# Five expert tiles planned two steps early in a retention and mixture-of-experts kernel, with another opening and shorter rank matmuls

## The chip, the cores and the metric

The kernel runs on one core of one Trainium2 chip. The metric is the device time of one execution in microseconds (us); lower is better. All tensors are float32. The engines are TensorE (PE, its weight loads PEld), VectorE (DVE), ScalarE (ACT), GpSimd (POOL) and SyncE (SP, which issues the plain DMAs).

## The reference

For x of 2 sequences by 1024 tokens by 128 features:

```python
x = x + attn(layernorm(x)); x = x + moe(layernorm(x))
# attn: 8 heads, D = 64, V = 128
q, k, v, g = h @ Wq.T, h @ Wk.T, h @ Wv.T, h @ Wg.T      # q and k are rotated
o = ((q @ k.T) * D**-0.5 * decay_h) @ v                  # causal, decay by head
o = normalise_per_head(o) * gn_weight + gn_bias
attn = (o * silu(g)) @ Wo.T
# moe: 8 experts, top 1, F = 512
e = argmax(z @ centroids.T)                              # one expert for each token
moe = z + relu((normalise(z) * ln_g[e] + ln_b[e]) @ W1[e] + b1[e]) @ W2[e] + b2[e]
```

How many of the 2048 tokens go to each expert is known only at run time.

## The kernel before

**Attention.** The time axis is cut into 8 chunks of 128 positions, both sequences together, so a chunk has 256 tokens. `step(n)` works on chunk n: scores, mask, `retain` (the output from the scores and from a running `state`), head statistics, `update_state`; beside it the projections of chunk n+1 and the tail of chunk n-1 (`turn_z`, the gate with silu(g), `project_out`, the second layer norm, logits, `choose`). `last_step` does this for chunk 7 and then chunk 7's own tail. A projection is three float32r matmuls on high and low parts (`split3`, L590); the low part of the weights, `w_lo`, is made at the start from `w_raw` minus its rounded copy `w_hi`.

**Routing.** The experts are served in tiles of 128 tokens. Each expert has its own region of 2048 rows in `bucket`, in device memory. Once `choose(n)` has the expert of chunk n's tokens, `rank_tokens` (L665) counts by two matmuls how many earlier tokens chose the same one, `place_tokens` (L969) makes of it a row number, and `to_bucket` (L350) writes the 256 rows there with two indirect DMAs. In step n this is done for chunk n-2; the last step does chunks 5 and 6, and chunk 7 follows. Only then DVE makes the plan (L1139 to L1152): which expert and which rows each slot has. There are 16 + 7 = 23 slots, enough for any split of the tokens.

**Slots.** For each slot SP loads 128 rows (`value_load` of the row number, then a DMA, L297 and L298), ACT copies the expert's weights into place (`fetch_weights`, L570), PE turns the rows (L841), runs the first layer (L850) and the second (L865), DVE does the elementwise work, POOL writes the result to the tokens' places (L439). Eight loads are in flight (`LOADS`).

**What sets the order.** Each engine runs its own instruction list, written out by hand, strictly in order, and waits on semaphores. Where PE has nothing to do at the end of the attention it runs `spare_matmuls` (L769) into a bank that nobody reads.

## Time and profile before

| what | value |
|---|---|
| median of 3 runs (lowest to highest) | 300.63 us (299.14 to 300.71) |
| the profiled execution | 300.44 us |
| its span, first to last instruction | 298.4 us |
| PE busy | 276.6 us (93%) |
| DVE busy | 226.8 us (76%) |
| POOL busy | 173.0 us (58%) |
| ACT busy | 163.0 us (55%) |
| SP DMAs of bucket rows | 23 of 132 KB, median 2.1 us from issue to landing |

All times below count from the start of the span, unless a time of the whole execution is meant; 2.04 us of the execution lie outside the span. The span has four stretches: the opening (0 to 24 us), the chunk steps (24 to 208), the last step and what follows it up to the first slot's first layer (208 to 247, "the drain"), and the slots (247 to the end). A busy share is a mean over stretches with different limits, so each stretch is read by itself. The engines' busy times do not say who waits for whom; for that, the timeline of one engine shows idle time in brackets with what ended it.

### The profile page before, as it was taken

To read this page: it belongs to the slowest core of one execution; us is meant where nothing else is said; L and a number is where in the kernel's file an instruction comes from. 1 tells how busy PE (TensorE), PEld (TensorE's weight loads), DVE (VectorE), ACT (ScalarE), POOL (GpSimd) and SP (SyncE) were. 2 spreads that over 40 slices of the span, in tenths; PEclk is the share of its full clock that TensorE was granted. 3 is DMA by queue.
4 is the path that set the end of the run, shared out by engine and by line. 5 is a ranking of instruction groups with operands and counts; after the bars stand their busy time and mean duration, and the time that the engine had idled before them with its cause. 6 is when DMAs were issued, how large, how long until landed. Compare 5 with 4: busy or idle time off the path is not lost.

```text
span 298.4 us, 7507 instructions
## 1 busy us (share of the span) xinstructions
PE 276.6 (93%) x2457; PEld 256.7 (86%) x2457; DVE 226.8 (76%) x786; ACT 163.0 (55%) x380; POOL 173.0 (58%) x198
## 2 busy tenths in 40 slices
PE   0799989999999999999999999999899898999990
PEld 0768978999998899899899989999898798999990
DVE  2589988887877796887869687877478718999990
ACT  3833485477349725854773495357465034666630
POOL 3064725851986397379729855972668711555552
PEclk9999999999999999999999999999999889999997
DMA  7999999999910001000000000010001023233300
GB/s 229 353 411 386 425 403 386 384 386 384 314 43 2 0 2 38 0 0 18 18 0 0 36 0 0 3 40 0 2 0 40 36 79 112 83 108 98 107 20 0
DMA packets 19212, 36.90 MB, mean 124 GB/s; under 512 B 2273, under 2 KB 8548, under 8 KB 18800
## 3 DMA queue, kind: packets, MB, share of 16 engines
q1 hardware_dynamic: 17680, 33.33, 31.5%
q0 software_dynamic: 1504, 3.22, 3.0%
q8 instruction: 15, 0.25, 0.3%
q14 instruction: 13, 0.11, 0.1%
HBM read 15.08 MB, written 21.92 MB: 124 GB/s over the span
## 4 chain that ended last, share of the span: by engine, by line
PE 68%; issue 11%; POOL 9%; DVE 3%; DMA 3%; ACT 3%; SPq 1%; POOLq 0%; DVEq 0%
PE bankU L715 10%; PE bankA L696 8%; POOL out L439 7%; PE bankU L710 5%; PE bankU L654 5%; PE bankA L679 2%; PE bankB L679 2%; PE bankB L724 2%; PE bankA L592 2%; PE bankC L724 2%; PE bankC L592 2%; PE bankA L594 2%; PE bankC L594 2%; PE bankC L593 2%; PE bankA L593 2%
## 5 line engine op out<-in xcount | busy, mean ns | idle before, releaser
L335 POOL TENSOR_TENSOR yT<-yT,sg 128x512 f32<-128x512 f32 x28 | 35.5, 1291 | 43.1 <-ACT yT L484 43.1
L467 ACT ACTIVATE z<-bankU,small 128x128 f32<-128x128 f32 x124 | 45.6, 488 | 26.8 <-POOL small L324 26.8
L319 POOL TENSOR_TENSOR small<-small,half_row 128x8 f32<-128x8 f32 (+3 forms) x34 | 41.6, 1224 | 23.7 <-DVE small L928 11.3
L439 POOL DMA_INDIRECT out<-sg,w_raw x23 | 22.3, 971 | 30.9 <-DVE sg L1188 30.6
L925 DVE BATCH_NORM_STATS2 st_u<-bankU 128x6 f32<-128x128 f32 x128 | 26.9, 282 | 14.4 <-PE bankU L715 14.4
L484 ACT ACTIVATE yT<-bankU,gn 128x256 f32<-128x256 f32 x64 | 30.1, 575 | 14.2 <-PE bankU L654 14.2
L715 PE MATMUL bankU<-v_sb,prob 128*128 128x128 f32 x256 | 32.6, 281 | 0.0
L715 PEld LDWEIGHTS bankU<-v_sb,prob 128*128 128x128 f32 x256 | 29.9, 191 | 1.8
L574 ACT ACTIVATE qkT<-w 128x512 f32 x23 | 14.5, 629 | 26.4 <-PE bankU L850 16.3
L329 POOL TENSOR_TENSOR rot_q<-rot_q,rot_sin 128x512 f32<-128x512 f32 x16 | 20.5, 1282 | 12.6 <-DVE rot_sin L919 12.6
L1176 DVE TENSOR_SCALAR sg<-bankU,b_cur 128x128 f32<-128x128 f32 x92 | 25.9, 343 | 1.6 <-PE bankU L850 0.7
L696 PE MATMUL bankA<-wo,yT 128*128 128x128 f32 x224 | 26.2, 275 | 0.0
L696 PEld LDWEIGHTS bankA<-wo,yT 128*128 128x128 f32 x224 | 25.6, 192 | 0.0
L850 PE MATMUL bankU<-sg,qkT 128*128 128x128 f32 x184 | 24.3, 275 | 0.6 <-DVE sg L1161 0.6
L865 PE MATMUL bankU<-v_sb,sg 128*128 128x128 f32 x184 | 24.2, 276 | 0.3 <-DVE sg L1176 0.3
L477 ACT ACTIVATE sg<-bankA 128x512 f32<-128x512 f32 (+1 forms) x8 | 4.8, 599 | 34.2 <-PE bankA L594 34.2
L850 PEld LDWEIGHTS bankU<-sg,qkT 128*128 128x128 f32 x184 | 22.4, 192 | 0.8 <-issue 0.8
L865 PEld LDWEIGHTS bankU<-v_sb,sg 128*128 128x128 f32 x184 | 22.3, 192 | 0.5 <-issue 0.5
L329 POOL TENSOR_TENSOR rot_k<-rot_k,rot_sin 128x512 f32<-128x512 f32 (+1 forms) x16 | 20.6, 1288 | 0.0
L353 POOL DMA_INDIRECT bucket<-rows,to_row x16 | 16.6, 1035 | 6.4 <-issue 3.9
L710 PE MATMUL bankU<-state,qkT 64*128 64x128 f32 x224 | 16.3, 284 | 0.8 <-issue 0.8
L772 PE MATMUL bankD<-cst 128*128 128x128 f32 x108 | 15.1, 299 | 1.3 <-DVE route L975 1.3
(216 smaller groups left out, 749.3 us busy)
## 6 DMA issues: line engine op xcount, KB each, us to landing
bucket<-fill SPq DMA_DIRECT2D x8, 2112.0 KB, 21.0
w<-in_w SPq DMA_DIRECT2D x2, 2048.0 KB, 21.5
w_raw<-bucket SPq DMA_DIRECT2D x23, 132.0 KB, 2.1
w_raw<-in_wqkvg SPq DMA_DIRECT2D x3, 512.0 KB, 4.7
cst<-in_constants SPq DMA_DIRECT2D x1, 1536.0 KB, 9.5
bucket<-fill SPq DMA_DIRECT2D x1, 924.0 KB, 20.9
x_all<-in_x SPq DMA_DIRECT2D x2, 384.0 KB, 7.5
cst<-in_constants SPq DMA_DIRECT2D x1, 768.0 KB, 6.3
```

The lines of the kernel that those rows point to most:

```text
L319: return pool.tensor_tensor(out_ap, in_ap, half_row[:, 0:in_ap.shape[1]], ALU.pow)
L329: pool.tensor_tensor(rotated(n, i), rotated(n, i), rot_sin[:, i % 2, :], ALU.add).then_inc(rot_add, 1)
L335: pool.tensor_tensor(y, y, sg[:, ds(n % 2, 1), 2 * j:2 * j + 2, :].rearrange("p a h n -> p (a h n)"), ALU.mult).then_inc(y_done, 1)
L439: pool.indirect_dma_start(out=out.rearrange("b t d -> (b t) d"), in_=eout[:, k % RING, :], in_offset=None, out_offset=bass.IndirectOffsetO ...
L467: a = act.activation(z[:, b, h * V:(h + 1) * V], bankU[b][h % 2][:, (h // 2) * V:(h // 2 + 1) * V], ACT.Identity, scale=rs_u[:, b, h:h + 1 ...
L484: a = act.activation(yT[:, h, :], bankU[j // 2][j % 2][:, (h % 2) * 256:(h % 2) * 256 + 256], ACT.Identity, scale=gn[:, 0, h:h + 1], bias= ...
L696: mm = pe.matmul(bankA[:, b * HID:(b + 1) * HID], yT[:, h, b * P:(b + 1) * P], wo[:, h, :], start=(h == 0), stop=(h == H - 1))
L710: pe.matmul(bankU[b][par][:, p * V:(p + 1) * V], qkT[hs, 2 * b, p * P:(p + 1) * P], state[hs, b, p * V:(p + 1) * V], start=p == 0, stop=Fa ...
L715: mm = pe.matmul(bankU[b][par][:, p * V:(p + 1) * V], prob[:, b, par, p * P:(p + 1) * P], v_sb[:, b, h * V:(h + 1) * V], start=not prev, s ...
L850: mm = pe.matmul(bankU[0][k % 2][:, c * P:(c + 1) * P], w1_cur[:, k % 2, c * P:(c + 1) * P], exT[:, k % 2, :], start=True, stop=True)
L865: mm = pe.matmul(bankU[1][k % 2][:, 0:HID], hidT[:, k % 2, c, :], w2_cur[:, k % RING, c * HID:(c + 1) * HID], start=(c == 0), stop=(c == F ...
L925: ins = eng.bn_stats(st_u[:, b, h, :], bankU[b][h % 2][:, (h // 2) * V:(h // 2 + 1) * V])
```

## The change

**Early tiles.** Chunks 0 to 5 have 1536 tokens. However they are split over 8 experts, at least 5 tiles are full (1536 - 8 x 127 is over 4 x 128). As soon as chunk 5's choices are known, at the start of the last step, `totals` counts the tokens of each expert and `plan_early` on DVE picks the first 5 full tiles (`EARLY`); SP loads their rows once chunk 5 is in `bucket`. ACT copies the weights of their experts into the old cosine table, PE turns, multiplies and multiplies again, ACT does the hidden layer, POOL adds `b2` to the rows, DVE adds up, POOL writes out. 18 slots are left (`LATE`); their plan leaves out what is done. 11 loads can be in flight.

**Opening.** The first chunk's x is one DMA, the weights come in four parts (512, 512, 1024, 1024 columns), each x chunk has its own wait, DVE normalises chunk 0 in place of ACT, ACT loads the silu table first, and POOL makes the low part of the value weights.

**Ranks.** `chosen`, `before` and the triangular and all-ones matrices are float32r, so a rank matmul is one pass and not two. The home row of a token's expert is added in `place_tokens` (two instructions, one for each sequence, in place of one), which now stands ahead of the fourth rotation.

```diff
+EARLY = NT - 2 * B - (E - 1)
+LATE = SLOTS - EARLY
-LOADS = 8
+LOADS = 11
+W_PARTS = (slice(0, 512), slice(512, 1024), slice(1024, 2048), slice(2048, 3072))
 # sync
+            sp.dma_start(x_all[:, :, 0, :], x_rows[:, :, 0, :]).then_inc(x_in_sem[0], 16)
+            for i, s in enumerate(W_PARTS):
+                sp.dma_start(w_raw[:, s], wqkvg_in[:, s]).then_inc(w_in[i], 16)
...
+            sp.wait_ge(early_plan, 1)
+            for b in range(B):
+                sp.wait_ge(pay_out[b], 16 * (NC - 2))
+            for g in range(EARLY):
+                load_rows(g)
             sp.wait_ge(plan_done, 1)
 # gpsimd
+            def early_rows(a):
...
+                e = pool.value_load(expert_i[0:1, a:a + 1], min_val=0, max_val=E - 1)
+                pool.wait_ge(e_in[a], 16)
+                pool.tensor_tensor(early_resid[:, a, :], erow[:, a, 0:HID], b2_rep[:, ds(e * HID, HID)],
+                                   ALU.add).then_inc(early_resid_done, 1)
             def last_step():
                 n = NC - 1
                 for j in range(4):
                     gate(n - 1, j)
+                rows_ready(n - 2)
+                to_bucket()
                 rstd_heads(n, 0)
                 rstd_heads(n, 1)
-                rows_ready(n - 2)
-                to_bucket()
+                for a in range(EARLY):
+                    early_rows(a)
                 rstd_tokens(n - 1)
...
+            pool.wait_ge(w_hi_done, 4)
+            pool.tensor_tensor(w_lo[:, values], w_raw[:, values], w_hi[:, values].bitcast(F32), ALU.subtract).then_inc(v_lo_done, 1)
 # scalar
+            def early_weights(a, e):
+                act.activation(early_w[:, 0, a, :], w1[:, ds(e * F, F)], ACT.Copy)
+                act.activation(early_b1[:, a, :], b1[:, ds(e * FC, FC)], ACT.Copy)
+                act.activation(early_w[:, 1, a, :], w2[:, :, :, :].rearrange("p e c d -> p (e c d)")[:, ds(e * F, F)],
+                               ACT.Copy).then_inc(early_w_done, 1)
...
             def last_step():
                 n = NC - 1
                 for j in range(4):
                     weigh_heads(n - 1, j)
+                act.wait_ge(early_plan, 1)
...
+                for a in range(EARLY):
+                    experts.append(act.value_load(expert_i[0:1, a:a + 1], min_val=0, max_val=E - 1))
+                for a in range(4):
+                    early_weights(a, experts[a])
                 normalise_heads(n, 0, range(H)).then_inc(z_done, 1)
                 copy_x2(n - 1, bankB)
                 normalise_heads(n, 1, range(0, H, 2)).then_inc(z_done, 1)
                 copy_logits(n - 1, bankB)
+                for a in range(4):
+                    early_input(a, experts[a])
                 for j in range(4):
                     weigh_heads(n, j)
+                for a in range(4, EARLY):
+                    early_weights(a, experts[a])
                 copy_x2(n, bankB)
                 copy_logits(n, bankB)
+                early_hidden(0)
+                early_input(4, experts[4])
+                for a in range(1, EARLY):
+                    early_hidden(a)
 # tensor, rank_tokens and last_step
-                pe.matmul(o, cst[:, C_TRI], chosen.rearrange("p b e -> p (b e)"), start=True, stop=False)
-                pe.matmul(o, cst[:, C_ONES], before.rearrange("p b e -> p (b e)"), start=False, stop=True).then_inc(rank_mm, 1)
+                pe.matmul(o, tri_ones[:, 0, :], chosen_r, start=True, stop=False)
+                pe.matmul(o, tri_ones[:, 1, :], before_r, start=False, stop=True).then_inc(rank_mm, 1)
...
-                spare_matmuls(5)
+                for a in range(4):
+                    early_turn(a)
                 turn_z(n, n - 1, False)
...
                 logits(n, bankB)
-                spare_matmuls(7)
+                early_first(0)
+                early_first(1)
+                rank_tokens(n, bankA)
+                totals(bankC[:, 0:E])
+                early_second(0)
+                for a in range(1, EARLY):
+                    if a + 1 < EARLY:
+                        early_first(a + 1)
+                    early_second(a)
+                spare_matmuls(4)
...
-            spare_matmuls(34)
 # vector, step
                 mask_scores(n)
-                for i in range(4):
+                for i in range(3):
                     rotate(n + 1, i)
                 if prev2:
                     place_tokens(n - 2, bankA)
+                rotate(n + 1, 3)
...
+            def plan_early(total):
...
+                link(eng.tensor_reduce(ntile, full, AX.X, ALU.add))
+                link(eng.tensor_tensor_scan(tile_end, ntile, zero8, 0.0, ALU.add, ALU.add))
+                link(eng.tensor_scalar(early_end[:, 1:E + 1], tile_end, float(EARLY), None, ALU.min))
+                eng.tensor_tensor(early_done, early_end[:, 1:E + 1], early_end[:, 0:E], ALU.subtract)
+                under, under2 = below[:, 0:EARLY, :], below2[:, 0:EARLY, :]
+                link(eng.tensor_tensor(under, early_end[:, 1:E + 1].unsqueeze(1).broadcast_to([1, EARLY, E]),
...
+                eng.tensor_copy(expert_i[:, 0:EARLY], passed[:, 0:EARLY]).then_inc(early_plan, 1)
...
             def last_step():
                 n = NC - 1
                 mask_scores(n)
+                place_tokens(n - 2, bankA, at=256)
+                plan_early(bankA[0:1, 256 + B * E:256 + B * E + E])
                 head_stats(n, 0)
                 head_stats(n, 1)
-                place_tokens(n - 2, bankC)
```

On ACT, in the last step (`yT` is `weigh_heads`, `z` is `normalise_heads`, `x2T` and `logit` are copies for the router), the list before is:

```order
L484 ACTIVATE yT<-bankU,gn 128x256 x8
L467 ACTIVATE z<-bankU,small 128x128 x8
L490 ACTIVATE x2T<-bankB 128x256
L467 ACTIVATE z<-bankU,small 128x128 x4
L494 ACTIVATE logit<-bankB 128x16
L484 ACTIVATE yT<-bankU,gn 128x256 x8
```

and now it is (`cst<-w` and `early_b<-b` are an early tile's weights, `state<-bankD` its input):

```order
L546 ACTIVATE yT<-bankU,gn 128x256 x8
L623 TENSOR_LOAD expert_i
L623 ISA x2
...
L593 ACTIVATE cst<-w 128x512
L594 ISA
L594 ACTIVATE early_b<-b 128x4
L595 REGISTER_ALU
L595 ACTIVATE cst<-w 128x512
...
L529 ACTIVATE z<-bankU,small 128x128 x8
L552 ACTIVATE x2T<-bankB 128x256
L529 ACTIVATE z<-bankU,small 128x128 x4
L556 ACTIVATE logit<-bankB 128x16
```

Five loads of expert numbers and four tiles' weights now stand between the two `yT` groups ahead of `z`; four `state` inputs follow `logit`.

On DVE, at the start of the last step (`prob` is the mask, `st_u` the head statistics), before:

```order
L996 TENSOR_TENSOR prob<-bankC,cst 128x512
L925 BN_STATS st_u<-bankU 128x6 x8
L893 TENSOR_TENSOR small<-st_u 128x8
L894 TENSOR_TENSOR small<-st_u 128x8
L895 TENSOR_TENSOR small<-st_u 128x8
```

and now (`rot_sin` holds the plan; the `route` rows with 1x8 are counts by expert):

```order
L1157 TENSOR_TENSOR prob<-bankC,cst 128x512
L1134 SCALAR_TENSOR_TENSOR route<-bankA,route,counts 128x8 x2
L1139 TENSOR_REDUCE to_row<-route 128x2
L1236 TENSOR_TENSOR rot_sin<-bankA,cst 1x96
L1240 TENSOR_REDUCE route<-rot_sin 1x8
L1241 SCALAR_TENSOR_TENSOR route<-route 1x8
L1242 TENSOR_SCALAR route<-route 1x8
L1243 TENSOR_TENSOR route<-route 1x8
L1245 TENSOR_TENSOR rot_sin<-route,cst 1x40
L1247 TENSOR_TENSOR rot_sin<-rot_sin,route 1x35
...
L1083 BN_STATS st_u<-bankU 128x6 x8
```

The placing of chunk 5 moved up from behind both head statistics, and the early plan of 13 instructions stands ahead of them.

On PE, around the last `turn_z` (`bankU<-cst,z`), before:

```order
L772 MATMUL bankD<-cst 128x128 x2
L732 MATMUL bankB<-cst,x 128x128 x2
L772 MATMUL bankD<-cst 128x128 x2
L738 MATMUL bankB<-centred,x2T 128x8 x2
L772 MATMUL bankD<-cst 128x128 x5
L654 MATMUL bankU<-cst,z 128x128 x16
```

and now:

```order
L875 MATMUL bankD<-cst 128x128 x2
L835 MATMUL bankB<-cst,x 128x128 x2
L875 MATMUL bankD<-cst 128x128 x2
L841 MATMUL bankB<-centred,x2T 128x8 x2
L888 MATMUL bankD<-cst,w_raw 128x128 x4
L757 MATMUL bankU<-cst,z 128x128 x16
```

Four turns of loaded rows, each with a wait for its load, replaced five spare matmuls.

## Rows read from the trace of the kernel before

**Rows 1.** Slots: POOL's timeline, first and 20th store (start, us, what, idle before)

```profile
251.98 0.97 POOL L439 DMA_INDIRECT out<-sg,w_raw  x1 [11.82 <-DVE sg L1188]
...
287.98 0.97 POOL L439 DMA_INDIRECT out<-sg,w_raw  x1 [0.93 <-DVE sg L1188]
```

**Rows 2.** The chain that ended last, in order of time: two steps, and chunk 7's rows

```profile
113.83 3.57 PE bankA L696 x32
...
140.86 3.57 PE bankA L696 x32
...
239.18 2.45 DMA bucket<-rows,to_row
...
242.65 2.16 DMA w_raw<-bucket
```

**Rows 3.** Waits, 60 to 210 us (total us, times, longest)

```profile
PEld bankU L732 <- ACT z L467: 0.8, 4, 0.2
```

**Rows 4.** One chunk step: PE's, POOL's and DVE's timelines

```profile
131.37 0.29 PE L669 MATMUL bankA<-route,cst 128*128 128x16 f32 x2
...
134.92 1.29 POOL L329 TENSOR_TENSOR rot_k<-rot_k,rot_sin 128x512 f32 x1
136.17 2.52 POOL L335 TENSOR_TENSOR yT<-yT,sg 128x512 f32<-128x512 f32 x2
...
134.39 0.16 DVE L975 TENSOR_TENSOR route<-bankA,route 128x16 f32<-128x16 f32 x1
...
136.71 0.78 DVE L893 TENSOR_TENSOR small<-st_u 128x8 f32<-128x8 f32 x1
137.42 1.30 DVE L894 TENSOR_TENSOR small<-st_u 128x8 f32<-128x8 f32 x1
138.64 0.16 DVE L895 TENSOR_TENSOR small<-st_u 128x8 f32<-128x8 f32 x1
```

**Rows 5.** The opening: timelines of DVE, POOL, ACT and PE

```profile
3.49 0.87 DVE L1099 BATCH_NORM_STATS2 st_x<-x_all 128x6 f32<-128x128 f32 x4 [2.48 <-DMA x_all<-in_x]
...
5.47 1.04 POOL L319 TENSOR_TENSOR small<-small,half_row 128x4 f32<-128x4 f32 x1 [3.69 <-DVE small L1103]
...
6.18 1.06 ACT L544 ACTIVATE w_hi<-w_raw 128x1024 fp32r<-128x1024 f32 x1 [4.18 <-DMA w_raw<-in_wqkvg]
7.14 0.86 ACT L456 ACTIVATE xn<-x_all,small 128x128 f32<-128x128 f32 x2
...
9.84 0.55 PE L592 MATMUL bankA<-xT_hi,w_hi 128*128 128x256 f32 x1 [1.02 <-DVE xT_lo L902]
```

**Rows 6.** The last step: timelines of POOL and ACT

```profile
209.42 4.94 POOL L335 TENSOR_TENSOR yT<-yT,sg 128x512 f32<-128x512 f32 x4 [5.65 <-ACT yT L484]
...
218.31 2.90 ACT L467 ACTIVATE z<-bankU,small 128x128 f32<-128x128 f32 x8 [6.23 <-POOL small L324]
...
224.62 3.76 ACT L484 ACTIVATE yT<-bankU,gn 128x256 f32<-128x256 f32 x8 [1.28 <-PE bankU L654]
```

**Rows 7.** The plan's last instruction on DVE, then ACT's timeline

```profile
239.43 0.17 DVE L1152 TENSOR_SCALAR expert_i<-rot_sin 1x23 int32<-1x23 f32 x1
...
240.48 0.63 ACT L574 ACTIVATE qkT<-w 128x512 f32 x1 [7.61 <-DVE expert_i L1152]
...
241.63 0.61 ACT L574 ACTIVATE qkT<-w 128x512 f32 x1
```

**Rows 8.** ACT's loads of expert numbers (ns minimum/median/maximum, first and last start)

```profile
L573 ACTq TENSOR_LOAD <-expert_i x23: 273/277/474, 239.6 to 285.8; - x23
```

**Rows 9.** From the plan to the first layer: timelines of SP and PE

```profile
242.65 7.38 SPq L298 DMA_DIRECT2D w_raw<-bucket  x7
...
236.74 9.48 PE L772 MATMUL bankD<-cst 128*128 128x128 f32 x68 [1.26 <-DVE route L975]
246.07 0.27 PE L841 MATMUL bankA<-cst,w_raw 128*128 128x128 f32 x1
...
247.05 1.13 PE L850 MATMUL bankU<-sg,qkT 128*128 128x128 f32 x8 [0.60 <-DVE sg L1161]
```

**Rows 10.** Busy time of 236 to 242 us: PE, PEld, DVE, ACT, POOL, granted clock, DMA

```profile
236.00:242.00 6.00, 5.26 (x32) 5.26 (x33) 3.28 (x15) 1.52 (x4) 2.51 (x3) 0.72 0.12 45
```

334 lines of the change are left out of this document (232 added, 102 removed).

## The prediction

> **What bounds the kernel now.** I read the chain that ended last in order of time, then the timeline of each engine in each stretch, then the list of waits. Four stretches have four limits.
>
> The slots run at a fixed pace: from the first store to the 20th 19 periods pass, (287.98 - 251.98) / 19 = 1.895 us [rows 1].
>
> The chunk steps repeat every 140.86 - 113.83 = 27.03 us [rows 2]. PE looks like the bound (no idle time that counts), but the list of waits shows PE's turn of x2 (L732) waiting for ACT's head normalisation, 0.8 us over 4 steps [rows 3]. That ACT work waits for POOL, which goes without a break through rotations and gates [rows 4] to the stores and the head roots. So the loop runs from `turn_z` over ACT and POOL back to L732, and PE's work ahead of L732 has no weight in it.
>
> The drain is one serial chain: POOL's gates and ACT's normalisation and `weigh_heads` [rows 6], then the gates, `project_out`, the router, chunk 7's stores (the second takes 2.45 us from 239.18 to landing), SP's first load (issued 242.65, landed 2.16 later) [rows 2], the slots. The rows were there at 242.65 + 2.16 = 244.81, but PE turned the first at 246.07, because its 34 spare matmuls ran from 236.74 for 9.48 us [rows 9]. They ran long at a low clock: the granted clock is 0.72 in the mean over 236 to 242 us [rows 10], so part of it was at the lower level.
>
> In the opening, chunk 0's x is there at 3.49 (DVE), POOL's root is done soon after 5.47 + 1.04, but ACT stands in the conversion of 1024 weight columns (6.18, 1.06 us) until it normalises at 7.14; PE's projections start at 9.84 [rows 5].
>
> **The change, part by part.** The sum is made against the profiled execution: 300.44 us, of which 298.4 are span. It lies 0.19 below the median shown, 300.63.
>
> 1. *Five slots fewer.* 5 x 1.895 = -9.47 us. The late slots do the same work per slot, and their loads are issued further ahead (11 in flight, not 8), so I keep the period.
>
> 2. *Opening.* x of chunk 0 is one DMA, not the second of two half a microsecond apart: -0.5. Two statistics instructions of four go: 0.87 / 2 = -0.44. So POOL starts at 4.53, not 5.47, and is done at about 5.85 (1.04 and a short product). DVE normalises then, and has first made the low part of 512 columns, whose DMA is half as large; ACT is free for the copy of the turned x. The chain from normalisation to the first projection is the same length, 9.84 - 7.14 = 2.70 us, a little less as DVE needs about 0.65 for what took ACT 0.86: 5.9 + 2.4 = 8.3, not 9.84. Taken: -1.5. Bounds: 0 (if a weight part lands late, or its wait eats it) and -2.0. The other edits here (silu table early, value weights' low part on POOL, `tri_ones` on DVE) lie beside PE's 24 projection matmuls and cost nothing; POOL's subtraction, 2 x 1.29 for 1024 columns by its 512-column row [rows 4], ends before PE needs the values. It would cost up to 2.6 if that cover went.
>
> 3. *Short ranks.* A rank is two matmuls of two passes each, the first pair starting at 131.37 [rows 4]; half goes, some 0.2 us in each of 5 steps. It stands ahead of L732, where PE already waits for ACT: gain 0. At most, if PE's list were the loop after all, -1.0. `place_tokens` now stands ahead of the fourth rotation and takes about 0.4 us of DVE. POOL takes up that rotation at 134.92 [rows 4], when its third ends, and DVE has it ready at about 134.4; it comes 0.4 to 0.5 later, just in time. Taken 0; bounds -1.0 and +0.5 over the five steps.
>
> 4. *The early plan and what it pushes.* This is the term that I weigh most. On DVE the plan starts once PE has done totals and ranks behind `turn_z`, at about 210.3. Free of others, placing and planning are some 14 short instructions of 0.2: done at 213.1, when DVE would idle anyhow. But POOL's four gates run from 209.42 to 214.36 [rows 6]. Each step shows what that does: L893, with both inputs in SBUF, takes 0.78 beside POOL's gates and the next, L894, 1.30; L895, after the gates (136.17 + 2.52), 0.16. L975, with one input in PSUM, takes 0.16 beside POOL's rotation [rows 4]. So each two-input instruction waits for the running gate to end. Three of the plan's (scan, difference, comparison) come in turn at gate ends 211.9, 213.1 and 214.4; about 1.1 us of plan follows. The expert numbers are there at 215.5, not 213.1.
>
> The Trainium skill ("SBUF: State Buffer", section on who interferes with whom) says that VectorE and GpSimd share one port pair by an exclusive lock, which a VectorE instruction with two SBUF inputs needs and one with a single SBUF input does not. By that rule the plan would be held up as here, and the placing inside the rotations not at all.
>
> ACT then waits for the plan ahead of its normalisation. From plan to first weight copy took 240.48 - 239.43 - 0.17 = 0.88 us with one load of an expert number [rows 7]. There are four more: 0.277 each [rows 8], about 0.57 with the two register instructions behind each; 2.3 us. Four tiles' weights at 241.63 - 240.48 = 1.15 make 4.6 [rows 7]. So ACT begins `z` at 215.5 + 0.9 + 2.3 + 4.6 = 223.3, not 218.31 [rows 6]. The roots that it waited for are there by about 220.4 (POOL stores chunk 5 first now). Twelve normalisations and the x2 copy take 4.7: `turn_z` at 228.0. PE's four early turns are not late: chunk 5's second store starts at about 216.5, lands 2.45 later, SP needs about 1.0 to its first load and 7.05 / 6 = 1.18 from load to load [rows 9]; the fourth has landed at 219.9 + 3.5 + 2.2 = 225.6. Then ACT's four `early_input` (0.36 each, by 2.90 / 8 of rows 6) stand ahead of `weigh_heads`: 228.1 + 1.5 = 229.6, not 224.62. Shift: +5.0. Bounds: +2.7 (plan not held by gates) and +6.5.
>
> Everything behind it (gates, `project_out`, router, stores) keeps its lengths; placing has one instruction more, +0.1.
>
> 5. *Start of the slots.* Spare matmuls no longer stand in front of the rows. But `turn_rows(1)` stands ahead of the first layer, so the second load counts: 244.81 + 1.18 = 245.99, and 0.15 for the turn, + 5.1 = 251.2, against 247.05 [rows 9]: +4.2 for parts 4 and 5 together. The five tiles' own work has to be over by then. PE starts it behind chunk 7's logits, at about 237.4. A layer is about 0.95 (1.13 for a pipelined group [rows 9]); four `Relu` on ACT 1.5 per tile; alternating they need about 11.7: 249.1, behind the stores' and loads' time. POOL's five additions and stores lie beside it, too.
>
> Sum: -9.47 - 1.5 + 0 + 4.2 = -6.8; 300.44 - 6.8 = **293.6 us**.
>
> **Rivals.**
>
> *A, the plan is not held up.* If one-partition instructions slip past the gates, the weights end at 220.9 and the drain grows by +1.9, not 4.2: 291.3. For it: the plan's operands are tiny. Against it: so are L893's and L894's, 128x8. Chance 0.2.
>
> *B, a low clock reaches the early tiles or the slots.* PE now idles from about 222 to 226.6 and loses 46 spare matmuls. In the kernel before 1.26 us of idle at 236 was followed by a stretch in which the mean granted clock was 0.72 over 6 us, so 0.28 x 6 = 1.7 us were lost there, unseen as PE only ran spares [rows 9, 10]. One such stretch in chunk 7's `project_out` or in the early layers is partly covered; two cost +1.7 to +3.4: 295.3 to 297, taken 296. Against it: waits on PE are covered by ACT's pace. Chance 0.2.
>
> *C, the early tiles don't hide.* Then the change doesn't do what it says. If each tile goes first layer, `Relu`, second layer without overlap, 3.4 us, five take 17 from 237.4, 254.4, 3.2 late: 296.8; with both layers at the lower clock level 5.3 a tile, 264, and 306 would come out, 300 halfway. For it: each tile crosses engines twice. Against it: two banks alternate and PE's list interleaves them. Chance 0.06, taken 300.
>
> *D, slower: the moved placing breaks the loop.* `place_tokens` runs while POOL rotates. If its two instructions (one tensor and one scalar in SBUF, the rest in PSUM) each waited for a rotation of 1.24, the fourth rotation would be ready 2.5 us late in 5 steps, and POOL's chain with it: +12.3, 305.9. It decides from (302 - 293.6) / 5 = 1.7 us a step. For it: L894's 1.30; against it: L975's 0.16 at the same place. Chance 0.04. The Trainium skill's rule counts one SBUF tensor input here and would set it to 0.
>
> **How the numbers follow.** Forecast 0.48, A 0.2, B 0.2, C 0.06, D 0.04, another 0.02. The forecast's own range is 291.5 to 295.5 (opening 0 to -2.0, ranks -1.0 to +0.5, ACT's shift). A reaches down to 290.3 with the ranks' gain, B up to 297; so I give 290.0 to 297.3, about 0.8. This kernel's measurement can't tell less than 0.5%, 1.5 us, from no change. Faster by more: forecast, A, B and half of C, 0.91; within: 0.04; slower: D and the tail of C, 0.05.
>
> **What would show it.** Slots: 18 stores, 1.895 apart. Opening: first projection at 8.3. Loop: period still 27.03, L732 waiting longer for ACT, by about 0.2 a step. Plan: on DVE, scan, difference and comparison at 0.6 to 1.3 each, ending with POOL's gates; ACT's first early weight 9.3 us after the start of POOL's gates (6.9 in A), `z` 13.9 us after it, where rows 6 have 218.31 - 209.42 = 8.89; a gap on PE of about 4 us ahead of the last `turn_z`. Slots start: first layer 4.2 us later against those gates than before, right behind the second load's landing. Wrong: if PE's early layers, not the loads, stand right ahead of the first turn (C), if the granted clock is low behind 240 (B), or if the period has changed (D).

## The result, and the profile after

The changed kernel takes 296.67 us in the median (296.58 to 296.87), against 300.63. The ratio as measured is 0.9896, with a 95% interval of 0.9866 to 0.9927; the two medians by themselves give 0.987, at the interval's lower end. So it is faster, by 2.2 to 4.0 us (3.1 by the ratio, 4.0 by the medians), where 6.8 were forecast: about half. The time lies in the range given (290.0 to 297.3), near its upper end. The profiled execution has a span of 294.9 us, 3.5 less than before.

The span falls into stretches that can be set side by side: up to the first turn of x2 (L732 before, L835 after), the five steps from there to POOL's four gates of the last step, the drain from the gates to the first late slot's first layer (before: the first slot's), from there to the third late store, and the stores behind it. A few more rows of before, with those of [rows 1, 6, 9], give its marks. They are PE's timeline at the first turn of x2, and one period and four periods later:

```profile
65.11 0.44 PE L732 MATMUL bankU<-cst,x 128*128 128x128 f32 x2
92.21 0.44 PE L732 MATMUL bankU<-cst,x 128*128 128x128 f32 x2
...
173.28 0.44 PE L732 MATMUL bankU<-cst,x 128*128 128x128 f32 x2
```

and POOL's third store:

```profile
255.76 0.97 POOL L439 DMA_INDIRECT out<-sg,w_raw  x1 [0.93 <-DVE sg L1188]
```

The same marks in the kernel after. PE's timeline (start, length, what, idle before and its end): the first projection, three turns of x2, the part of the drain in which PE had nothing to do, and the first slots:

```profile
7.98 0.58 PE L693 MATMUL bankA<-xT_hi,w_hi 128*128 128x256 f32 x1 [0.93 <-DVE xT_lo L1060]
...
63.77 0.44 PE L835 MATMUL bankU<-cst,x 128*128 128x128 f32 x2
91.24 0.44 PE L835 MATMUL bankU<-cst,x 128*128 128x128 f32 x2 [0.59 <-ACT z L529]
...
173.18 0.44 PE L835 MATMUL bankU<-cst,x 128*128 128x128 f32 x2 [0.54 <-ACT z L529]
...
226.30 1.02 PE L841 MATMUL bankB<-centred,x2T 128*128 128x8 f32 x4 [4.32 <-ACT x2T L552]
...
228.06 3.62 PE L757 MATMUL bankU<-cst,z 128*128 128x128 f32 x16
...
250.35 0.30 PE L991 MATMUL bankA<-cst,w_raw 128*128 128x128 f32 x1 [1.05 <-DMA w_raw<-bucket]
251.83 0.33 PE L991 MATMUL bankB<-cst,w_raw 128*128 128x128 f32 x1 [1.18 <-DMA w_raw<-bucket]
252.00 1.06 PE L1004 MATMUL bankU<-sg,qkT 128*128 128x128 f32 x8
...
253.15 1.92 PE L1004 MATMUL bankU<-sg,qkT 128*128 128x128 f32 x8
```

POOL's timeline of after: a step's fourth rotation, the last step's gates, the third late store and the last:

```profile
134.59 1.29 POOL L368 TENSOR_TENSOR rot_k<-rot_k,rot_sin 128x512 f32 x1 [0.31 <-DVE rot_sin L1077]
...
209.24 4.94 POOL L374 TENSOR_TENSOR yT<-yT,sg 128x512 f32<-128x512 f32 x4 [5.90 <-ACT yT L546]
...
261.82 0.97 POOL L492 DMA_INDIRECT out<-sg,w_raw  x1 [0.83 <-DVE sg L1401]
...
289.01 0.97 POOL L492 DMA_INDIRECT out<-sg,w_raw  x1 [0.30 <-issue]
```

| stretch | before | after | difference | forecast |
|---|---|---|---|---|
| to the first turn of x2 | 65.11 | 63.77 | -1.34 | -1.5 |
| five steps, to the gates | 144.31 | 145.47 | +1.16 | 0 |
| gates to the first late layer | 37.63 | 42.76 | +5.13 | +4.2 |
| to the third late store | 8.71 | 9.82 | +1.11 | 0 |
| to the last store | 36.66 | 27.19 | -9.47 | -9.47 |
| sum | | | -3.41 | -6.8 |

Each entry is a difference of two starts above or in the rows of before. What is behind the last store makes the rest of the span's -3.5. So the slots and the opening came as forecast; three stretches that should have cost nothing, or less, took 1.16, 0.93 and 1.11 more. The forecast's exact terms add up to -6.77, so 3.2 of the 3.4 that it missed are these three.

**The loop.** PE's turn of x2 now waits half a microsecond in most steps, which the list of waits, 60 to 210 us, sums up (us in total, times, longest); [rows 3] had 0.8 us in its place:

```profile
PEld bankU L835 <- ACT z L529: 3.5, 5, 0.8
...
POOL rot_k L368 <- DVE rot_sin L1077: 1.2, 4, 0.3
```

The second row is new, and is what starts it. DVE's timeline of after shows why, in the upper four rows (the lower three belong to the plan):

```profile
132.52 0.35 DVE L1134 SCALAR_TENSOR_TENSOR route<-bankA,route,counts 128x8 f32<-128x8 f32 x2
132.90 0.17 DVE L1139 TENSOR_REDUCE to_row<-route 128x2 uint32<-128x16 f32 x1
133.12 0.69 DVE L1074 TENSOR_TENSOR rot_k<-bankC,cst 128x512 f32 x1
133.72 0.68 DVE L1077 TENSOR_TENSOR rot_sin<-bankC,cst 128x512 f32<-128x512 f32 x1
...
210.82 0.94 DVE L1241 TENSOR_TENSOR_SCAN route<-route 1x8 f32<-1x8 f32 x1
211.79 1.19 DVE L1242 TENSOR_SCALAR route<-route 1x8 f32<-1x8 f32 x1
213.02 1.18 DVE L1243 TENSOR_TENSOR route<-route 1x8 f32<-1x8 f32 x1
```

Placing takes 133.12 - 132.52 = 0.60 ahead of the fourth rotation. DVE is done with it at 133.72 + 0.68 = 134.40, and POOL starts at 134.59, 0.19 later, and 0.31 after its third ended. The period is (173.18 - 91.24) / 3 = 27.31, against (173.28 - 92.21) / 3 = 27.02. In the kernel before, DVE's last instruction for the same rotation is

```profile
133.79 0.68 DVE L919 TENSOR_TENSOR rot_sin<-bankC,cst 128x512 f32<-128x512 f32 x1
```

so it was ready at 134.47, and POOL took it at 134.92 [rows 4].

**The drain.** ACT's timeline of after, first weight copy, first `z` of the last step, and `weigh_heads`:

```profile
218.55 0.63 ACT L593 ACTIVATE cst<-w 128x512 f32 x1 [6.65 <-issue]
...
223.11 2.87 ACT L529 ACTIVATE z<-bankU,small 128x128 f32<-128x128 f32 x8
...
229.80 3.77 ACT L546 ACTIVATE yT<-bankU,gn 128x256 f32<-128x256 f32 x8
```

Against the gates' start, the first weight stands at 9.31, `z` at 13.87 and `weigh_heads` at 20.56 ([rows 6]: 15.20). The first two are the forecast's 9.3 and 13.9. The last is 0.36 beyond its +5.0, and behind it the forecast is missed by another 0.6: PE idled 4.32 us, ran the early turns late (ACT waits 0.70 for them ahead of `weigh_heads`) and then 16 `turn_z` matmuls in 3.62. Busy time by engine and the granted clock (seventh figure of a row) in three stretches of after:

```profile
12.00:13.00 1.00, 1.00 (x6) 1.00 (x6) 0.00 (x0) 0.68 (x2) 1.00 (x2) 1.00 1.18 315
...
226.00:229.00 3.00, 2.70 (x13) 2.70 (x14) 1.08 (x7) 2.30 (x8) 2.45 (x8) 0.50 0.00 0
...
252.00:255.00 3.00, 3.00 (x19) 2.96 (x19) 2.25 (x8) 1.25 (x3) 0.00 (x0) 0.67 0.47 143
```

0.50 is the lower of the two clock levels, 1.2 GHz, for the whole stretch. At 252 to 255 part of the time is at it, behind PE's waits of 1.05 and 1.18 for the first rows; the second late slot's first layer takes 1.92, the first's 1.06.

### The profile page after: what moved, and what is told of

The parts are those of the page before. It is cut to its first block and busy times, and to the rows that moved or that the text cites. A ratio compares the mean times of both kernels' runs of the same rounds, so it can differ in the third digit from the quotient of the medians.

```text
span 294.9 us, 7318 instructions
## 1 busy us (share of the span) xinstructions
PE 267.6 (91%) x2349; PEld 247.4 (84%) x2349; DVE 227.2 (77%) x798; ACT 167.9 (57%) x404; POOL 177.5 (60%) x206
## 5 line engine op out<-in xcount | busy, mean ns | idle before, releaser
L358 POOL TENSOR_TENSOR small<-small,half_row 128x2 f32<-128x2 f32 (+2 forms) x35 | 42.3, 1209 | 23.5 <-DVE small L1298 9.4
L492 POOL DMA_INDIRECT out<-sg,w_raw x18 | 17.5, 970 | 20.7 <-DVE sg L1401 20.4
L1389 DVE TENSOR_SCALAR sg<-bankU,b_cur 128x128 f32<-128x128 f32 x72 | 20.3, 344 | 2.4 <-PE bankU L1004 1.8
L1004 PE MATMUL bankU<-sg,qkT 128*128 128x128 f32 x144 | 19.9, 283 | 0.0
L675 ACT ACTIVATE qkT<-w 128x512 f32 x18 | 11.4, 632 | 14.9 <-PE bankU L1004 13.7
L1023 PE MATMUL bankU<-v_sb,sg 128*128 128x128 f32 x144 | 19.5, 281 | 0.0
L1004 PEld LDWEIGHTS bankU<-sg,qkT 128*128 128x128 f32 x144 | 18.3, 200 | 0.0
L1023 PEld LDWEIGHTS bankU<-v_sb,sg 128*128 128x128 f32 x144 | 18.2, 199 | 0.0
L757 PE MATMUL bankU<-cst,z 128*128 128x128 f32 x128 | 17.4, 294 | 0.0
```

The source lines that it names most:

```text
L358: return pool.tensor_tensor(out_ap, in_ap, half_row[:, 0:in_ap.shape[1]], ALU.pow)
L492: return pool.indirect_dma_start(out=out.rearrange("b t d -> (b t) d"), in_=rows_out, in_offset=None, out_offset=bass.IndirectOffsetOnAxis ...
L1004: mm = pe.matmul(bankU[0][k % 2][:, c * P:(c + 1) * P], w1_cur[:, k % 2, c * P:(c + 1) * P], exT[:, k % 2, :], start=True, stop=True)
L1023: mm = pe.matmul(bankU[1][k % 2][:, 0:HID], hidT[:, k % 2, c, :], w2_cur[:, k % RING, c * HID:(c + 1) * HID], start=(c == 0), stop=(c == F ...
L1389: ins = eng.tensor_scalar(hidT[:, k % 2, c, :], bankU[0][k % 2][:, c * P:(c + 1) * P], b1_cur[:, k % RING, c:c + 1], 0.0, ALU.add, ALU.max)
```

## Experiments

The theory: the missing 3 us are two losses, the moved placing (about 1 us) and the low clock behind PE's idle times (about 2). The rivals: that ACT's early weights and the plan cost more than the forecast had, and that the opening gave less. All runs at a glance, by the stretches of the table above (us of one profiled execution; the last column is from the first late layer to the span's end). The second column is the median of the timed runs, the third the ratio to the kernel before on the same chip, with its interval:

| kernel | us | ratio | to first turn | five steps | drain | slots |
|---|---|---|---|---|---|---|
| before | 300.63 | | 65.11 | 144.31 | 37.63 | 51.35 |
| after | 296.67 | 0.9896 (0.9866 to 0.9927) | 63.77 | 145.47 | 42.76 | 42.90 |
| e1 | 295.68 | 0.9864 (0.9832 to 0.9897) | 63.80 | 144.73 | 43.09 | 41.68 |
| e2 | 291.29 | 0.9717 (0.9685 to 0.9748) | 63.25 | 145.55 | 38.83 | 41.67 |
| e3 | 294.67 | 0.9825 (0.9794 to 0.9857) | 63.12 | 145.56 | 41.78 | 41.94 |
| e4 | 299.96 | 1.0005 (0.9978 to 1.0032) | 64.07 | 144.84 | 36.66 | 51.23 |
| e5 | 291.06 | 0.9711 (0.9683 to 0.9739) | 63.70 | 145.62 | 39.07 | 41.71 |
| e6 | 291.02 | 0.9699 (0.9668 to 0.9731) | 63.38 | 145.51 | 39.60 | 41.81 |
| e7 | 298.76 | 0.9960 (0.9938 to 0.9982) | 62.76 | 144.30 | 36.61 | 51.23 |
| e8 | 290.42 | 0.9690 (0.9662 to 0.9719) | 62.34 | 145.66 | 38.54 | 41.66 |
| e9 | 289.39 | 0.9635 (0.9613 to 0.9657) | 63.11 | 145.30 | 37.28 | 41.81 |
| e10 | 293.40 | 0.9773 (0.9750 to 0.9797) | 63.16 | 144.92 | 42.18 | 41.74 |
| e11 | 289.90 | 0.9650 (0.9635 to 0.9665) | 63.22 | 145.36 | 36.76 | 42.76 |

In e11 the first late layer is moved itself, so its last two columns count only together.

**e1: the placing back behind the fourth rotation.**

```diff
-                for i in range(3):
+                for i in range(4):
                     rotate(n + 1, i)
                 if prev2:
                     place_tokens(n - 2, bankA)
-                rotate(n + 1, 3)
```

> The changed kernel with one edit undone: in the chunk steps the placing stands behind the fourth rotation again (the last step is left as changed). Theory: the placing, 0.60 us of VectorE, makes POOL's fourth rotation come 0.31 us late in each step, and that is the whole growth of the period (27.03 to about 27.3). Expected: period 27.03 again, no wait of POOL for the fourth rotation, the last chunk's gates about 1.1 us earlier than in the changed kernel (209.24), and about 295.5 us in all. Rival: the period grew for another reason (the two extra instructions, or PE's shorter ranks that set POOL and VectorE side by side otherwise): then 296.7, and the period stays at 27.3.

The five steps take 144.73, 0.74 less than after; the intervals of the two medians overlap. The waits of 60 to 210 us in e1:

```profile
PE bankA L693 <- DVE route L1134: 0.6, 4, 0.2
PEld bankU L835 <- ACT z L529: 0.5, 3, 0.2
```

The turn of x2 waits 0.5 and no longer 3.5, and POOL's wait for the fourth rotation is gone. So the move of the placing is the cause of most of the loop's loss, 0.74 of 1.16 us. 0.42 us stays: PE now waits 0.15 a step for the placing, which frees the ranks' bank ahead of the next projection, and the period is 27.14, not 27.02. By this wait the new placing is in the way at either place; no run tests that part by itself.

The rest of what this profile gains on after's, 1.22 us in the slots, is not the placing. PE's second turn of late rows, the second late slot's first layer and the clock there:

```profile
251.46 0.33 PE L991 MATMUL bankB<-cst,w_raw 128*128 128x128 f32 x1 [1.33 <-DMA w_raw<-bucket]
...
252.66 1.06 PE L1004 MATMUL bankU<-sg,qkT 128*128 128x128 f32 x8
```

```profile
252.00:255.00 3.00, 2.92 (x25) 2.65 (x24) 2.74 (x11) 1.65 (x4) 0.00 (x0) 1.00 0.52 129
```

PE waits longer than in after (1.33 against 1.18), and yet the clock stays at 1.00 here. So the wait alone does not decide the low clock at the slots; what else does is open.

**e2: early weights, inputs and turns behind ACT's `weigh_heads`.** In ACT's list (PE's early turns follow them behind `project_out`):

```diff
-                for a in range(4):
-                    early_weights(a, experts[a])
                 normalise_heads(n, 0, range(H)).then_inc(z_done, 1)
...
-                for a in range(4):
-                    early_input(a, experts[a])
                 for j in range(4):
                     weigh_heads(n, j)
-                for a in range(4, EARLY):
+                for a in range(3):
                     early_weights(a, experts[a])
                 copy_x2(n, bankB)
+                early_input(0, experts[0])
+                early_input(1, experts[1])
                 copy_logits(n, bankB)
```

> The changed kernel with the work for the early tiles taken out of ScalarE's and PE's way in the last step: ScalarE copies the early tiles' weights and scales their inputs behind weigh_heads of the last chunk instead of ahead of its normalisation, PE turns the early tiles behind project_out. The five loads of the expert numbers stay where they are, and so does the plan. Theory: the weights (218.55 to 223.11) are on the chain, but only 2.9 us of the 4.8 us by which z starts later than before are theirs, since the root that z waits for ended at 220.1 in the changed kernel (the plan holds VectorE back by 1.8 us). Expected: z at 220.2, weigh_heads 3 to 3.5 us earlier than 229.80, the first late layer at about 248.7 instead of 252.00, and 293.2 to 293.8 us in all. Rival 1: the early tiles' layers, now begun later against the stores, end last: first late layer at 250 to 252, 295 to 296.7. Rival 2: the weights are all of it: z at 218.5, 291.9.

291.29: the largest gain of one edit. ACT's timeline of e2, where the gates start at 208.80:

```profile
219.70 2.90 ACT L529 ACTIVATE z<-bankU,small 128x128 f32<-128x128 f32 x8 [8.25 <-POOL small L363]
...
225.09 3.76 ACT L546 ACTIVATE yT<-bankU,gn 128x256 f32<-128x256 f32 x8 [0.73 <-PE bankU L760]
```

`z` stands at +10.90, not +13.87, and `weigh_heads` at +16.29, not +20.56. So of the 4.98 by which the change delayed `z`, 2.97 are ACT's weights and 2.01 remain without them, where ACT waits for POOL's roots: the plan holds DVE's statistics, which those roots need (e6 says how much of it is the plan). PE waits 0.41 for the first late rows where it waited 1.05, and the slots take 41.67, not 42.90. The work that the prediction put on the path, 4.6 for weights and 1.5 for inputs, could hide behind `weigh_heads`.

**e3: spare matmuls into PE's idle times.**

```diff
                 turn_x2(n - 1, bankB)
-                spare_matmuls(2)
+                spare_matmuls(20)
                 logits(n - 1, bankB)
...
-                spare_matmuls(4)
+                spare_matmuls(8)
...
             turn_rows(0)
+            spare_matmuls(5)
             turn_rows(1)
```

> The changed kernel with 27 more spare matmuls on PE in its three gaps: 18 ahead of the logits of chunk 6 (where PE waits 4.3 us), 4 ahead of the first late turn, 5 between the first and the second late turn. Theory: the low granted clock (0.50 from 226 to 232, 0.67 from 252 to 255, 0.77 from 255 to 258) costs about 0.5 us in the drain and 1.1 us at the first two late tiles. Expected: turn_z of the last chunk takes 2.0 us, not 3.6, the second late first layer 1.06, not 1.92, and about 295.1 us in all. Rival: the second late load or the stores set the start, and what the clock takes is hidden: 296.4 to 296.9. If the spares are themselves in the way, up to 297.5.

PE's timeline of e3, `turn_z` and the first late layer, and the clock of the two stretches that were low:

```profile
227.14 1.97 PE L757 MATMUL bankU<-cst,z 128*128 128x128 f32 x16 [0.30 <-ACT z L529]
...
250.46 1.07 PE L1004 MATMUL bankU<-sg,qkT 128*128 128x128 f32 x8
```

```profile
226.00:229.00 3.00, 2.70 (x26) 2.46 (x25) 1.27 (x8) 3.00 (x11) 2.22 (x7) 1.00 0.02 5
...
252.00:255.00 3.00, 2.88 (x24) 2.57 (x23) 3.00 (x13) 2.38 (x6) 0.00 (x0) 1.00 0.45 110
```

The clock stays at 1.00, `turn_z` takes 1.97 in place of 3.62, the drain 0.98 less, the slots 0.96 less; the median is 2.0 below after's. The drain of 41.78 is the forecast's own (251.2 - 209.42 = 41.78), to the hundredth by luck: e10, with the same edits behind the gates, has 42.18. So matmuls whose results nobody reads are worth 2.0 us here, and rival B is what happened.

**e4: the kernel before, with the placing moved ahead.**

```diff
-                for i in range(4):
+                for i in range(3):
                     rotate(n + 1, i)
                 if prev2:
                     place_tokens(n - 2, bankA)
+                rotate(n + 1, 3)
```

> The kernel before with the placing alone moved ahead of the fourth rotation, nothing else changed (its placing is 0.16 and 0.17 long plus the wait between them, about 0.37 in all, against 0.60 with the two new instructions). Theory: POOL takes up the fourth rotation when its third ends, 0.26 us after it could; so 0.37 of VectorE's work makes it come about 0.1 us late in each of five steps: period 27.1 to 27.15, 300.6 plus 0.3 to 0.6 us. Rival 1: the move alone costs what the changed kernel lost, 0.3 a step: 302. Rival 2: nothing, 300.6, and the growth needs the longer placing or the shorter ranks.

1.0005, with an interval of 0.8 us to either side: no difference that can be measured. The profile has 0.53 more in the five steps. The placing of the long ranks is shorter: 0.16 for its first instruction [rows 4], where after's two take 0.35. So the profile of the move alone shows less than the 0.74 that e1 took away, and a cost of half a microsecond is neither shown nor excluded. What this run also shows is that the drain of before scatters: 36.66 here, 37.63 in the profile shown.

**e5: e1 and e2, and some spare matmuls more.** The spares are 7 ahead of the logits, 3 behind them and 5 at the end.

```diff
-                spare_matmuls(2)
+                spare_matmuls(7)
                 logits(n - 1, bankB)
+                spare_matmuls(3)
```

> The three edits together: placing behind the fourth rotation (as in e1_place_back), the early weights, inputs and turns behind weigh_heads and project_out (as in e2_weights_behind), and 5 spare matmuls ahead of the logits of chunk 6, 3 behind them, 1 ahead of the first late turn. Theory: the losses are in three different places and add up. Expected from 291.29: 0.7 to 1.0 less from the placing (the last gates came 0.71 earlier), 0.5 to 0.8 less from the clock (turn_z of the last chunk took 3.28 us at a granted clock of 0.63 to 0.88): 289.5 to 290.1. Rival: ScalarE's list of early work, now the longest in the drain, or the early layers end last, so that an earlier start is not passed on: 290.8 to 291.3.

A miss: 291.06, the same as e2. The loop is no shorter (145.62). One step of it holds the loss: the first takes 28.04, against 27.13 in e1. The sixth fill of the bucket on SP and the first gate of that step on POOL, in the timelines of e5:

```profile
51.53 5.78 SPq L314 DMA_DIRECT2D bucket<-fill  x1
...
74.06 2.55 POOL L374 TENSOR_TENSOR yT<-yT,sg 128x512 f32<-128x512 f32 x2 [6.90 <-ACT yT L546]
```

ACT's `weigh_heads` began at 71.93, and in e1 the gate starts 1.27 behind that (72.04, 73.31), so its input was ready at 73.20; POOL started 0.86 later. POOL stands in waits for the first six fills ahead of its loop, and the sixth, the row above, landed 22.0 us after its issue, at 73.5, 0.5 ahead of the gate. In e1 it landed at 72.2, early enough. The timeline names ACT as the releaser, though it had been done for 0.86. That it was the fill is argued from these times.

**e6: e2, with the early plan's small tiles in PSUM.**

```diff
-                link(eng.tensor_tensor_scan(tile_end, ntile, zero8, 0.0, ALU.add, ALU.add))
-                link(eng.tensor_scalar(early_end[:, 1:E + 1], tile_end, float(EARLY), None, ALU.min))
-                eng.tensor_tensor(early_done, early_end[:, 1:E + 1], early_end[:, 0:E], ALU.subtract)
+                link(eng.tensor_tensor_scan(early_tile_end, early_ntile, zero8, 0.0, ALU.add, ALU.add))
+                eng.tensor_scalar(early_start[:, 1:E + 1], early_tile_end, float(EARLY), None, ALU.min)
+                link(eng.tensor_scalar(early_end[:, 1:E + 1], early_tile_end, float(EARLY), None, ALU.min))
+                eng.tensor_tensor(early_done, early_end[:, 1:E + 1], early_start[:, 0:E], ALU.subtract)
```

> The kernel e2_weights_behind with the early plan's small values (counts, running sums, ends, passed, begun) in PSUM in place of SBUF, so that none of its instructions has two inputs in SBUF; one instruction more, and PE waits for the plan's end ahead of project_out of chunk 6. Theory: the plan is late (5.1 us from its first instruction to its last, of which 1.0 each for scan, minimum and difference) because instructions with their inputs in SBUF wait beside POOL's gates; a plan that reads PSUM does not. Expected: the plan takes 2.8 to 3.2 us, VectorE's statistics of the last chunk start at 213, not 214.9, POOL's first root at 216.3 (behind its two stores), z 1.4 us earlier, 289.9 us. Rival: one-partition instructions are held for another reason (the chain of waits, the table in SBUF as second input): scan, minimum and difference stay at about 1.0 each, 291.3.

DVE's timeline of e6: scan, minimum and difference, and the normalisation that is late afterwards:

```profile
210.49 0.17 DVE L1246 TENSOR_TENSOR_SCAN bankA<-bankA,route 1x8 f32<-1x8 f32 x1
210.69 0.16 DVE L1247 TENSOR_SCALAR route<-bankA 1x8 f32<-1x8 f32 x1
...
210.96 0.16 DVE L1249 TENSOR_TENSOR bankA<-bankA,route 1x8 f32<-1x8 f32 x1
...
226.78 0.60 DVE L1193 TENSOR_SCALAR z<-x,small 128x128 f32<-128x128 f32 x2 [1.01 <-POOL small L360]
```

0.94, 1.19 and 1.18 have become 0.17, 0.16 and 0.16: the prediction's reason for the late plan holds. `z` comes 9.46 and `weigh_heads` 14.85 behind the gates' start (208.89), both 1.44 earlier than in e2. So of the 2.01 that e2 left, 1.44 are the plan. The other 0.57 are POOL's list: chunk 5's two stores now stand ahead of the first root, which starts right behind them, 7.46 behind the gates' start (216.35), where before has 6.92 (216.34). But the drain is 39.60, 0.77 longer than e2's. POOL's and PE's timelines show who gave it back:

```profile
225.47 0.61 POOL L442 TENSOR_TENSOR rot_q<-w_raw,b_rep 128x128 f32<-128x128 f32 x1 [0.67 <-DMA w_raw<-bucket]
```

```profile
228.04 0.54 PE L796 MATMUL bankC<-wo,yT 128*128 128x128 f32 x2 [1.06 <-DVE yT L1099]
228.38 0.64 PE L796 MATMUL bankU<-wo,yT 128*128 128x128 f32 x2
```

POOL adds the early tiles' biases in list order, ahead of chunk 6's token roots; each of the five now waits for its load. So these roots come hardly earlier than in e2 (17.15 and 17.40 behind the gates). DVE's normalisation waits for them, DVE's second gate stands behind it in the list, and PE waits 1.06 for that gate. Then PE goes on at a mean granted clock of 0.59 from 228 to 230 and 0.56 from 230 to 232, and `project_out` ends 0.77 later than in e2. So the gain was held up by the list, and the low clock turned it into a loss.

**e7: the kernel before with the new opening alone.** The main edit, x of chunk 0 in one transfer and four parts of the weights:

```diff
-            for b in range(B):
-                sp.dma_start(x_all[:, b, 0:2, :], x_rows[:, b, 0:2, :]).then_inc(x_in_sem[0], 16)
+            sp.dma_start(x_all[:, :, 0, :], x_rows[:, :, 0, :]).then_inc(x_in_sem[0], 16)
```

> The kernel before with the opening of the changed kernel and nothing else of it (x of chunk 0 in one transfer, weights in four parts, normalisation on VectorE, the value weights' low part on POOL). Theory: the first projection starts at 8.0, not 9.84, and as the loop's period stays 27.03, all that is left of it at the first turn of x2 is kept to the end: 0.9 to 1.4 us, 298.9 to 299.4 against a median before of about 300.3. Rival: the loop takes it back by itself (something late from the opening, or a wait that comes earlier): the period grows, and the time is within 0.3 of before.

0.9960, a gain of 0.5 to 1.9 us, 1.2 in the middle, where the forecast had 1.5. The steps and the slots are those of before. The single profile has 2.35 in the opening and 1.0 in the drain, more than the timed runs bear out.

**e8: e5 and e6 together.** 

> e5_all with the plan in PSUM as in e6_plan_in_psum. Theory: the plan's delay is a fourth loss in a place of its own: 1.2 to 1.4 us below e5_all, 288.4 to 288.8. Rival: the early tiles' work (ScalarE's copies of weights, PE's early layers) then ends last at the start of the late tiles: within 0.5 of e5_all.

290.42. The drain is 38.54, 0.5 better than e5's; the loop keeps e5's loss: ACT was ready at 70.58 + 1.27 = 71.85, the sixth fill landed at 72.1 (issued at 50.04, 22.1 us to landing), and the gate starts at 72.60, again 0.5 later.

**e9: e8 without the two waits that e5 and e6 met.** The waits for the fills stand only ahead of the first store, and the early biases behind chunk 6's rows:

```diff
                 if prev2:
+                    for m in range(NC - 2):
+                        pool.wait_ge(fill_in[m], 16)
                     to_bucket()
...
-                for a in range(EARLY):
-                    early_rows(a)
                 rstd_tokens(n - 1)
                 add_rows(n - 1, True)
+                for a in range(EARLY):
+                    early_rows(a)
...
-            for n in range(NC - 2):
-                pool.wait_ge(fill_in[n], 16)
```

> e8_all_psum with two waits of POOL moved that came last there: POOL waits for the fill transfers of chunks 0 to 5 ahead of its first stores in a loop step, not ahead of the loop (in e5_all and e8_all_psum its first gate of the loop came 4.19 us after the last of these fills was issued, 0.8 us later than ScalarE had the heads ready); and POOL's five additions for the early tiles stand behind the token roots and rows of chunk 6, not ahead of them (there VectorE's second gate waited 1.06 us behind a normalisation that waited for these roots). Theory: both waits are what e8_all_psum lost against the sum of the parts: 0.7 to 0.8 from the fills, 0.8 to 1.0 from the additions; 288.6 to 289.0 against 290.42. Rival: the first is given back by the loop (ACT, PE), and the second ends at the late loads, which then land no earlier: 289.8 to 290.4.

POOL's timeline of e9, the first gate in the loop and the first store behind it:

```profile
72.62 2.56 POOL L376 TENSOR_TENSOR yT<-yT,sg 128x512 f32<-128x512 f32 x2 [6.06 <-ACT yT L548]
...
83.27 1.17 POOL L394 DMA_INDIRECT bucket<-rows,to_row  x1 [0.66 <-issue]
```

The gate starts when ACT is ready (71.35 + 1.27 = 72.62). But the sixth fill had landed at 72.05 in this execution (issued at 50.55, 21.5 us to landing), so the wait would hardly have come last here, and this run does not settle that point. The 4.19 us in its expectations count from the ninth fill (e5: 69.87), which is none of the six. The six waits cost something even when all of them are long satisfied: ahead of the store POOL idles 0.66, and 0.18 in e1, and the first step takes 27.60 where e1's takes 27.13. So the five steps are only 0.36 less than e8's, where 0.7 to 0.8 were expected. The drain is 37.28, 1.26 less than e8's. 289.39 is the fastest version: the early tiles now add at most 0.7 to the drain of before (37.63 in the profile shown, 36.6 in e4 and e7).

**e10: after with e1's and e3's edits, no other.** 

> The changed kernel with e1_place_back and e3_spares together and nothing else: the two losses that the sum of -6.8 us did not hold, the late fourth rotation and the low clock, taken away, while the early plan and weights stay where the change put them. Theory: 0.7 to 1.0 and 1.5 to 2.0 us add up: 293.7 to 294.4, which is the sum's 293.6 within 0.8. Rival: they overlap (the time is set by the stores' and loads' chain whatever PE does), 294.7 as e3_spares alone or above.

293.40, where the forecast was 293.6. With e1's edit already in, the spares are worth 2.3 us (295.68 to 293.40); with the spares already in, e1's edit is worth 1.3 (294.67 to 293.40). So the two losses are separate, and within the intervals they add up. With them removed, the forecast's sum comes out; its terms do so only roughly, and their errors cancel in part. In this profile the opening gives -1.95 (-1.5 forecast), the five steps +0.61 (0), the drain +4.55 (+4.2) and the slots -9.61 (-9.47).

**e11: e9 with the late turns behind the first layers.**

```diff
             turn_rows(0)
-            turn_rows(1)
             for k in range(LATE):
                 first_layer(k)
-                if k + 2 < LATE:
+                if k < 2:
+                    turn_rows(k + 1)
+                if 1 <= k < LATE - 2:
                     turn_rows(k + 2)
```

> e9_next_waits with PE's turn of the second late tile behind the first late tile's first layer, and the third behind the second's. Theory: the second load (landed 0.9 us behind the first) no longer stands ahead of the first layer: first layer about 0.9 us earlier, but the second first layer only 0.2 to 0.5, so 0.2 to 0.5 us in all. Rival: the steady pace of the slots is set by the third and fourth loads, and nothing is gained: within 0.2 of e9_next_waits.

A miss: 289.90, not different from e9. The first layer starts without waiting for the second load, but the second late slot's first layer is at 247.25, where e9 has 247.06, 38.7 behind the gates in both: nothing reaches the slots behind it.

## Why the prediction was right and wrong

Two steps of the prediction failed, and both were terms taken at nothing: in part 3 the moved placing, "just in time", which took about 1 us (0.74 of the five steps in e1's profile, 0.99 and 1.3 in the medians of e1 and e10), and behind part 5 the low clock, which was left out of the sum and took 2.0 us (e3; 2.3 in e10). The other terms held, within 0.4 us each.

1. *Five slots fewer*: right to a hundredth, -9.47. The period stayed.

2. *Opening*: right. -1.34 in the profile, -1.2 (0.5 to 1.9) in e7, for -1.5. The first projection is at 7.98 where 8.3 was forecast; part of what this gave is lost and found from run to run (below).

3. *Short ranks and the moved placing*: wrong, and the step that failed is "it comes 0.4 to 0.5 later, just in time", taken at 0. The placing takes 0.60, not 0.4, and from DVE's end to POOL's start 0.19 go, which the sum left out. In before DVE was ready at 134.47 and POOL took the rotation at 134.92 [rows 4], so the cover was 0.45 - 0.19 = 0.26 us. The period grew by 0.29 a step, and the five steps by 1.16, over twice the upper bound given, 0.5; 0.74 of it is the move (e1). That bound was drawn too close: it allowed for a late rotation but not for what follows it through POOL, the root and ACT to PE's turn. Rival D's mechanism, placing that waits out whole rotations, did not come: 0.35 for two instructions beside POOL's rotation.

4. *The early plan*: right in its reason and in its marks, 9.31 and 13.87 against 9.3 and 13.9. e6 shows the reason: with PSUM operands the same three instructions take 0.16 each. What the words missed is the minimum, which has one SBUF input and a constant and yet waited out a gate (1.19, and 0.16 in e6). The prediction had the scan, the difference and the comparison wait; the minimum took the comparison's place (that one starts as the last gate ends, and takes 0.18), so the sum came out by luck.

   The Trainium skill ("SBUF: State Buffer", section on who interferes with whom) was quoted without its exception: one SBUF input takes no shared port outside the modes that use two ports, and the same section lists `tensor_scalar` among the operations that can go into such a mode. The trace agrees, 1.19 against 0.16. By that list the minimum should have been counted.

5. *Start of the slots and the clock*: the mechanism of rival B was stated, priced at 1.7 to 3.4 and given a chance of 0.2, and left out of the sum. It took 2.0 us (e3: 296.67 - 294.67); between the two profiles, 0.98 in the drain and 0.96 at the slots. The argument against it, "waits on PE are covered by ACT's pace", failed in the drain: PE's 16 turns ran 1.65 longer than in e3, with ACT done before them. At the slots PE waits only a microsecond at a time for rows; after's profile has the low clock behind these waits and e1's has not, so this half is not in every execution. The same change had taken out 46 spare matmuls; the sum counted their removal as a gain for the rows and not as a loss of clock.

   Rivals A and C are out: the plan was held up, and PE's work on the early tiles ends at 248.4, before the rows come (it waits 1.05 and 1.18 for the loads).

So the forecast of 293.6 is what the kernel does without the loop's and the clock's losses (e10, 293.40), and the 296.67 lies where rival B's range, 295.3 to 297, put it: by luck in part, since 1 us of it is the loop's.

## What to carry to other kernels

Where the sum takes a moved step at nothing because "it is just in time", subtract the hand-over between the engines and the measured length, not an estimate, and see what the loop pays per step if it fails. Count spare or idle-filling matmuls that a change removes as part of what holds the clock, and price the first work behind every new idle time of PE at the lower level, as a bound. And look for the list position, not the duration: the same early weights cost 3 us of `z` ahead of `weigh_heads` and nothing seen behind it.

## What the hardware showed that was not expected

At the start, the granted clock reads 1.00 while matmuls run at half pace: in after, 256 columns start 0.21 us apart and take 0.41 each through 13.05, in the stretch of 12 to 13 us whose row above reads 1.00. The pace doubles at a different moment in each execution, in e3 (and in e4) by 13.0:

```profile
12.63 0.39 PE L693 MATMUL bankC<-xT_hi,w_hi 128*128 128x256 f32 x1
12.85 0.29 PE L694 MATMUL bankC<-xT_lo,w_hi 128*128 128x256 f32 x1
12.97 0.27 PE L695 MATMUL bankC<-xT_hi,w_lo 128*128 128x256 f32 x1
```

and in before only after 14.88. The first turn of x2 roughly goes with it: the same opening has it at 65.11 in before and 64.07 in e4, and the new one between 62.34 (e8, where the pace doubles earliest, by 11.2) and 63.80 (e1). No run separates this from other scatter. The Trainium skill ("TensorE: Matmul & The Clock Gate", Part 1) says that the number of slow matmuls at a kernel's start differs from run to run; these traces agree.

Two more: an instruction on eight elements of one partition took 1.19 us beside a running gate on POOL and 0.16 with its input in PSUM (e6); and six waits of POOL, all long satisfied, lengthened its idle time from 0.18 to 0.66 us (e1, e9).
